# Key stacks waited for by head row, with all keys projected before the values

## What was changed

Keys of both blocks are projected ahead of the values, with the queries of block 0. Then come all eight value tiles (two of them now in T0 and T1), and one query tile of block 1. The other query tile of block 1 is projected between the first two scores. Key loads are counted per block and head row, and issued in another order. Slot s of the first four waits for its own head row in both blocks, and evictions into `pt` wait for the parts that they overwrite. `qk_parts` is laid out by block first.

```diff
-    KQ = [[(which, blk, m) for which in "kq" for m in range(KD)] for blk in range(NBLK)]
-    VT = [range(4 * blk, 4 * blk + 4) for blk in range(NBLK)]
+    KQ = [(which, blk, m) for blk in range(NBLK) for which in "kq" for m in range(KD)]
+    LAST_Q = KQ[-1]
+    FQ = P // HD
...
+        for key in KQ[:6]:
+            plan.add(key, ("R0", "R1")[key[2]] if key[0] == "k" else "VM"[key[2]])
+        for t in range(TT):
+            plan.add(("v", t), ("T0", "T1", "V", "M")[t % 4])
+        for key in KQ[6:]:
+            plan.add(key, "VM"[key[2]])
...
         def sync_heads(sp, p, b):
...
-            for blk in range(NBLK):
-                for m in range(KD):
-                    p.free_of(sp, ("k", blk, m))
-                for f in range(P // HD):
-                    for r, part in enumerate((HI, LO, HI)):
-                        sp.dma_start(k_heads[r * HD:(r + 1) * HD, :, f, blk * 512:(blk + 1) * 512].bitcast(F32),
-                                     qk_parts[f * HD:(f + 1) * HD, 1, blk, :, part, :].bitcast(F32)).then_inc(ks_in, 16)
-                if blk == 0:
-                    store_queries(sp, p, blk)
+
+            def load_keys(blk, f):
+                for r, part in enumerate((HI, LO, HI)):
+                    sp.dma_start(k_heads[r * HD:(r + 1) * HD, :, f, blk * 512:(blk + 1) * 512].bitcast(F32),
+                                 qk_parts[f * HD:(f + 1) * HD, blk, 0, :, part, :].bitcast(F32)).then_inc(ks_in[blk][f], 16)
+
+            for m in range(KD):
+                p.free_of(sp, ("k", 0, m))
+            load_keys(0, 0)
+            load_keys(0, 1)
+            store_queries(sp, p, 0)
+            load_keys(0, 2)
             sp.wait_ge(q_stored[0], 16 * KD * (b + 1))
             load_queries(sp, 0)
+            for m in range(KD):
+                p.free_of(sp, ("k", 1, m))
+            load_keys(1, 0)
+            load_keys(1, 1)
+            load_keys(0, 3)
+            load_keys(1, 2)
+            load_keys(1, 3)
             store_queries(sp, p, 1)
+
+        def keys_in(eng, b, blk, fs):
+            for f in fs:
+                eng.wait_ge(ks_in[blk][f], 48 * (b + 1))
...
         def pe_heads(pe, p):
...
+            for key in KQ[:6]:
+                pe_kq(pe, p, key)
+            for t in range(TT):
...
+            pe_kq(pe, p, KQ[6])
...
-            dve_kq_low(dve, heads[b + 1], b + 1, 0)
+            dve_kq_low(dve, heads[b + 1], b + 1, KQ[:6])
             last_moments(TT // 2 - 1)
-            dve_kq_low(dve, heads[b + 1], b + 1, 1)
+            dve_kq_low(dve, heads[b + 1], b + 1, KQ[6:7])
             last_norm(TT // 2 - 1)
...
+                            if s == 0:
+                                act_kq_high(act, p, LAST_Q)
                         if 1 <= s <= SLOTS:
                             u, h = divmod(s - 1, 4)
-                            if s - 1 == 2:
-                                act.wait_ge(ks_in, 16 * K_LOADS * (b + 1))
+                            if s - 1 == 0:
+                                keys_in(act, b, 0, range(FQ))
+                            if s - 1 == 4:
+                                keys_in(act, b, 1, range(FQ))
+                            if s - 1 == 6:
                                 act.wait_ge(q_stored[1], 16 * KD * (b + 1))
...
                     score(0)
                     score(1)
+                    dve_kq_low(dve, p, b, [LAST_Q])
...
-                            if s == 2:
-                                dve.wait_ge(ks_in, 16 * K_LOADS * (b + 1))
+                            if s == 1:
+                                keys_in(dve, b, 0, range(FQ))
+                            if s == 5:
+                                keys_in(dve, b, 1, range(FQ))
+                            if s == 6:
                                 dve.wait_ge(q_stored[1], 16 * KD * (b + 1))
...
-                        if s == 0:
-                            pe.wait_ge(ks_in, 16 * K_LOADS * (b + 1))
+                        if t == 0 and h < FQ:
+                            for blk in range(NBLK):
+                                keys_in(pe, b, blk, [h])
...
                     scores(0)
+                    pe_kq(pe, p, LAST_Q)
                     scores(1)
```

More of the change, by code:

```diff
@@ L213, in gated_graph_layers @@
         with ExitStack() as a:
-            qk_parts = a.enter_context(nc.sbuf_tensor("qk_parts", [P, 2, NBLK, KD, 2, 512], F32R))
+            qk_parts = a.enter_context(nc.sbuf_tensor("qk_parts", [P, NBLK, 2, KD, 2, 512], F32R))
         with ExitStack() as a:
@@ L294, in gated_graph_layers @@
         q_stored = [sem(f"q_stored{i}") for i in range(NBLK)]
-        ks_in = sem("ks_in")
+        ks_in = [[sem(f"ks_in{blk}_{f}") for f in range(FQ)] for blk in range(NBLK)]
         qs_in = [sem(f"qs_in{i}") for i in range(2)]
         y_out = sem("y_out")
-        K_LOADS = NBLK * (P // HD) * 3
         w_in = [sem(f"w_in{i}") for i in range(2)]
@@ L340, in store_queries @@
                 sp.dma_start(q_d[:, m * P:(m + 1) * P, blk * 512:(blk + 1) * 512].rearrange("h p s -> p h s"),
-                             qk_parts[:, 0, blk, m, :, :].bitcast(F32)).then_inc(q_stored[blk], 16)
+                             qk_parts[:, blk, 1, m, :, :].bitcast(F32)).then_inc(q_stored[blk], 16)
         def sync_heads(sp, p, b):
             k_heads = kstack.rearrange("p (m f) s -> p m f s", m=KD)
-            for blk in range(NBLK):
-                for m in range(KD):
-                    p.free_of(sp, ("k", blk, m))
-                for f in range(P // HD):
-                    for r, part in enumerate((HI, LO, HI)):
-                        sp.dma_start(k_heads[r * HD:(r + 1) * HD, :, f, blk * 512:(blk + 1) * 512].bitcast(F32),
-                                     qk_parts[f * HD:(f + 1) * HD, 1, blk, :, part, :].bitcast(F32)).then_inc(ks_in, 16)
-                if blk == 0:
-                    store_queries(sp, p, blk)
+            def load_keys(blk, f):
[8 more added lines that the diff above has]
+            load_keys(0, 2)
             sp.wait_ge(q_stored[0], 16 * KD * (b + 1))
             load_queries(sp, 0)
+            for m in range(KD):
[5 more added lines that the diff above has]
+            load_keys(1, 3)
             store_queries(sp, p, 1)
+        def keys_in(eng, b, blk, fs):
+            for f in fs:
+                eng.wait_ge(ks_in[blk][f], 48 * (b + 1))
         def linker(eng, signal, steps):
@@ L420, in dve_split1, with dve_kq_low @@
                       act_t[:, LO, k, blk * 512:(blk + 1) * 512])
[L422 to L429, removed]
+        def dve_kq_low(dve, p, b, keys):
+            for key in keys:
+                which, blk, m = key
+                side = "kq".index(which)
+                dve.wait_ge(kq_hi, 8 * b + KQ.index(key) + 1)
+                dve.scalar_tensor_tensor(qk_parts[:, blk, side, m, LO, :], p.room(key)[:, 0:512], col["b" + which][:, m:m + 1],
+                                         qk_parts[:, blk, side, m, HI, :].bitcast(F32), ALU.add,
                                          ALU.subtract).then_inc(p.free_sem(key), 1)
@@ L442, in act_affine1, with act_kq_high @@
                 to_tmp(act, p, ("z1", blk, k), ACT.Identity, 512, scale=col["g1"][:, k:k + 1], bias=col["b1n"][:, k:k + 1])
-        def act_heads(act, p):
[L445 to L453, removed]
+        def act_kq_high(act, p, key):
+            which, blk, m = key
+            p.full_of(act, key)
+            act.activation(qk_parts[:, blk, "kq".index(which), m, HI, :], p.room(key)[:, 0:512], ACT.Identity,
+                           bias=col["b" + which][:, m:m + 1]).then_inc(kq_hi, 1)
+        def act_heads(act, p):
+            for key in KQ[:6]:
+                act_kq_high(act, p, key)
+            for t in range(TT):
+                p.full_of(act, ("v", t))
+                act.activation(vtok[:, t, :], p.room(("v", t))[:, 0:D], ACT.Copy).then_inc(p.free_sem(("v", t)), 1)
+            act_kq_high(act, p, KQ[6])
         def mm3(pe, dst, lhs, rhs, first, last):
@@ L512, in pe_turn1, with pe_kq @@
             turn_rows(pe, p, "z1", lambda i: z[:, i, :], blk, lambda i: pe.wait_ge(z1_ready, TT * b + 4 * blk + i + 1))
-        def pe_heads(pe, p):
[L515 to L531, removed]
+        def pe_kq(pe, p, key):
+            which, blk, m = key
+            p.unit_clear(pe, key)
+            for k in range(KD):
+                pe.wait_ge(split_done, p.splits["z1", blk, k] + 1)
+                ins = mm3(pe, p.room(key)[:, 0:512], parts(w_at[which], k, slice(m * P, (m + 1) * P)),
+                          parts(act_t, k, slice(blk * 512, (blk + 1) * 512)), k == 0, k == KD - 1)
+            ins.then_inc(p.full_sem(key), 1)
+        def pe_heads(pe, p):
+            for key in KQ[:6]:
+                pe_kq(pe, p, key)
+            for t in range(TT):
+                key = ("v", t)
+                p.unit_clear(pe, key)
+                bias_rows(pe, p.room(key)[:, 0:D], "v")
+                for k in range(KD):
```

(10 more changed lines are left out.)

## What the kernel has to compute

```python
nx = _ln(x, ln1_g, ln1_b)
q = (nx @ wq + bq).reshape(b, s, H, HD).transpose(0, 2, 1, 3)
k = (nx @ wk + bk).reshape(b, s, H, HD).transpose(0, 2, 1, 3)
v = (nx @ wv + bv).reshape(b, s, H, HD).transpose(0, 2, 1, 3)
bias = jnp.where(adj_matrix > 0, 0.1 * edge_attr_matrix * adjf, -jnp.inf)[:, None]
scores = jnp.einsum('bhqd,bhkd->bhqk', q, k) / np.sqrt(HD) + bias
attn = jax.nn.softmax(scores, axis=-1)
out = jnp.einsum('bhqk,bhkd->bhqd', attn, v)
...
mlp = jax.nn.gelu(n2 @ w1 + b1, approximate=False) @ w2 + b2
return x1 + mlp
```

## Baseline

| | before |
|---|---|
| device time, median (lowest to highest) | 2529.81 us (2527.6 to 2531.95) |
| the profiled execution: own time, span | 2528.91 us, 2527.0 us |
| busy: TensorE, VectorE, ScalarE, GpSimd | 89%, 68%, 55%, 36% |
| DMA, mean over the span | 82 GB/s |
| scores' matmuls (line 1279) | 376.2 us busy, 110.9 us idle ahead of them |
| boundary of graphs 0 and 1, 371 to 383 us | TensorE 0.88 us busy of 12, granted clock 0.65, DMA share 0.85 |

### Its profile

The page is one execution under the profiler, slowest core; times in us unless marked ns, Lnnn a source line. Parts: engine busy times, 40 slices in busy tenths (PEclk is TensorE's granted clock), DMA queues, the critical chain, the costliest instruction groups (busy, mean ns, idle before and its releaser), DMA issues. The chain is left out here.

```text
span 2527.0 us, 56366 instructions
## 1 busy us (share of the span) xinstructions
PE 2258.8 (89%) x21512; PEld 1866.0 (74%) x21512; DVE 1716.7 (68%) x3776; ACT 1384.8 (55%) x2627; POOL 912.8 (36%) x1100
## 2 busy tenths in 40 slices
PE   3799988999799997999979999799997999979997
PEld 3577976778677886778867788677885769857796
DVE  5687557865588655886558865688556876658753
ACT  3686237853388433884248832587335873358732
POOL 1342163412544125341344313443144331534215
PEclk9899998999899998999989999899998999989999
DMA  7322232122311224212241122412124221141210
GB/s 244 105 58 109 63 82 90 46 109 72 111 52 54 101 72 118 58 41 101 74 118 58 39 101 76 128 45 73 74 69 129 60 108 51 47 138 46 107 51 19
DMA packets 181010, 208.33 MB, mean 82 GB/s; under 512 B 13529, under 2 KB 149474, under 8 KB 178402
## 3 DMA queue, kind: packets, MB, share of 16 engines
q1 hardware_dynamic: 180706, 204.29, 26.2%
HBM read 148.66 MB, written 30.41 MB: 71 GB/s over the span
## 5 line engine op out<-in xcount | busy, mean ns | idle before, releaser
L1179 DVE CUSTOM_DVE_ANT_0 psum<-psum,bias 128x1024 f32<-128x1024 f32 x512 | 629.4, 1231 | 282.2 <-PE psum L1279 280.2
L1085 ACT ACTIVATE prob<-psum,negmax 128x1024 f32<-128x1024 f32 x512 | 570.1, 1113 | 102.9 <-DVE negmax L1179 101.6
L1288 PE MATMUL psum<-ident,prob 128*128 128x128 f32 x4096 | 567.2, 282 | 6.3 <-DVE pt L1206 2.4
L1288 PEld LDWEIGHTS psum<-ident,prob 128*128 128x128 f32 x4096 | 450.3, 143 | 114.7 <-issue 113.2
L1096 ACT ACTIVATE pt<-psum 128x512 f32<-128x512 f32 x640 | 369.2, 596 | 216.7 <-PE psum L1288 216.3
L1279 PE MATMUL psum<-late_or_stacks 96*128 96x512 f32 x1024 | 376.2, 451 | 110.9 <-DMA late_or_stacks<-q_parts 95.2
L1301 PE MATMUL psum<-pt,vtok 128*32 128x128 f32 x8192 | 328.2, 278 | 27.6 <-ACT pt L1096 15.2
L1301 PEld LDWEIGHTS psum<-pt,vtok 128*32 128x32 f32 x8192 | 195.1, 109 | 205.5 <-issue 185.7
L438 ACT ACTIVATE tmp<-psum,cols 128x256 f32<-128x256 f32 (+1 forms) x384 | 196.4, 525 | 242.6 <-PE psum L459 114.0
L1206 DVE COPY pt<-psum 128x512 f32<-128x512 f32 x384 | 263.8, 687 | 10.2 <-PE psum L1288 10.2
L381 POOL TENSOR_SCALAR bias<-adj_i 128x1024 f32<-128x1024 int32 x64 | 234.4, 3663 | 62.1 <-DMA adj_i<-in_adj 31.7
(11 more groups left out here) (133 smaller groups left out, 4643.7 us busy)
## 6 DMA issues: line engine op xcount, KB each, us to landing
late_or_stacks<-late_weights SPq DMA_DIRECT2D x16, 2560.0 KB, 12.9
adj_i<-in_adj SPq DMA_DIRECT2D x64, 512.0 KB, 4.0
adj_i<-in_adj_t SPq DMA_DIRECT2D x64, 512.0 KB, 4.2
late_or_stacks<-qk_parts SPq DMA_DIRECT2D x192, 128.0 KB, 2.4
late_or_stacks<-q_parts SPq DMA_DIRECT2D x192, 128.0 KB, 2.6
q_parts<-qk_parts SPq DMA_DIRECT2D x32, 512.0 KB, 4.0
xin<-in_x SPq DMA_DIRECT2D x8, 1024.0 KB, 5.4
out_y<-x SPq DMA_DIRECT2D x64, 128.0 KB, 1.7
```

The lines of the kernel that those rows point to most:

```text
L1085: act.activation(prob[:, s % 2, :], p.room(("s", s)), ACT.Exp, bias=negmax[:, s:s + 1], scale=-1.0, accum_out=rowsum[:, s:s + 1]).then_inc ...
L1179: dve.tensor_tensor_reduce(p.room(("s", s)), p.room(("s", s)), bias[:, t % 2, :], -1.0, BIG, ALU.add, ALU.min, negmax[:, s:s + 1]).then_in ...
L1288: ins = pe.transpose(p.room(("t", s, i))[:, k * P:(k + 1) * P], prob[:, s % 2, (4 * i + k) * P:(4 * i + k + 1) * P], ident[:, :])
```

## A guess before measuring

The prediction took the DMA queue, not an engine, to bound the kernel before each first score. Score 0 starts 7 us earlier, 5.7 us stay per boundary, and 8 x 5.7 = 45 us give 2486 us, range 2472 to 2505.

## Timing with the edit

Faster: a run takes 1.6% less time than it did.

The changed kernel takes 2490.1 us (median, 2489.41 to 2490.37), against 2530.88 us for the kernel before in runs beside it: a ratio of 0.9837, with a 95% interval of 0.982 to 0.9854. The profiled execution spans 2488.6 us, 38.4 less than before.

The account below looks back on a forecast made before the run.

Parts of the forecast that it names:

- The queue bounds the boundary: Before each part's first score: the DMA queue, not an engine, is the limit; TensorE idles about 11 to 12 us.
- The wait for the query stores: In the DMA queue before score 0: waiting for the query stores to land takes 4.0 us before the queries are issued.
- Five groups of keys after the queries keep part of it back: After the query loads: later key groups delay score 3, so 5.7 of score 0's 7 us stay per boundary.
- Eight parts, the first a little less: Over the eight batch parts: 8 x 5.7 = 45 us gained, a little less in the first.
- the way to the other side: In the one in-order queue: late rows, queries and adjacency tiles stall vector work 6 us per part, about 2540 us; slower 0.03.
- The last query costs little where the engines wait: Last query projection: six matmuls, 1.4 us, and two evictions fall where engines wait for keys, and cost little.
- Keys of both blocks ahead of the values: In the projections: second values move out of the way of the first score; no separate size given.

## Looking back

### Why the prediction was right, and where its sum was off

**The main cause.** The kernel was predicted at 2486 us and takes 2490.1, with a gain of 40.8 us where 45 were forecast. The gain comes from starting the first score when its own head row and the queries are there, while one DMA queue still brings the other head rows: 15.81 us after the queue's first key load at the boundary of graphs 0 and 1, against 22.80 before the change. Both halves are needed. With the new queue order but score 0 waiting for all 24 key loads, the kernel took 2547.33 us, slower than before the change (ratio 1.0073). With the waits by head row but the queries loaded last, it took 2542.51 us (1.0046). In both, score 0 started 22.8 us after the queue's first key load, as before the change. Most of what these two lose against the kernel before is lost in the first graph, where an adjacency tile comes late (9.6 of 15.4 and 9.3 of 13.7 us between the profiled spans). In each of the six middle parts they lose 0.8 us.

**The queue bounds the boundary.** This was right. The prediction laid out the queue's work in order (nine key loads, two query stores, their landing, the queries, three more keys) and put score 0 about 15.5 us after the first key load, against 15.81 measured at the boundary of graphs 0 and 1. Nothing moved faster: a key load still lands in 2.4 us, and the queue issues as many. One reading was too narrow: before the change the wait ahead of the first score was 10.9 to 13.2 us in the eight parts (11.9 on average), not 11 to 12 in each.

**The wait for the query stores.** The queue issues the queries only when their stores have landed, since they read what the stores wrote. The prediction took 4.0 us for it, from the landing time, and reached 369 us for the queries only because a group of three key loads falls into these 4.0 us; listed one after the other its terms give 371. At the boundary of graphs 0 and 1 the trace shows that overlap: the stores are issued by 366.87, three key loads until 369.78, and the queries follow at 370.46, so the queue issued nothing for 0.68 us. The three loads behind the stores were not free of them, it seems: they took 2.87 us, 0.96 each, against 0.64 for the first six. The Trainium skill, "DMA: Bandwidth & Descriptors", section "Two DMAs through the same engine are not ordered", says that placing both transfers on the same queue is no substitute for having the issuing engine wait on the first one's semaphore. By that rule the wait must stay, and the trace shows that it costs 0.68 us when three independent loads stand ahead of it.

**Five groups of keys after the queries keep part of it back.** Right, and well sized. The keys of later head rows still arrive one after the other, so of the 7 us by which score 0 moved the prediction kept 5.7 us a part at score 5. Score 5 came 5.97 us earlier at the first boundary, and the six middle parts of the profiled execution are 5.64 us shorter on average (302.92 against 308.56 us), the last 6.48.

**Eight parts, the first a little less.** The prediction multiplied the 5.7 us by eight and took off a little for the first graph's part. This is the term that was mis-sized. The first part did not gain 5 us, it lost 2.05 (311.67 against 309.62). The prediction had named the mechanism as the way to the other side, for all parts: the one queue waits in order for the last queries' low part, and adjacency tiles come late. A tile does stall vector work, for the 6 us named there, but in the first graph alone and for another reason. There the second adjacency tile is loaded behind the last query store, while later graphs load it during the layer before. The load was issued only 1.05 us later than before the change; VectorE was ready for it 6.2 us sooner. VectorE stood 5.49 us for it and TensorE 6.28. The delay by the queue as the prediction had it shows in the two kernels with one half of the change alone, where this load is issued over 8 us later than before. With that one load moved ahead of the keys the kernel took 2480.5 us (ratio 0.9812), and the first part fell to 303.82 us, 5.8 less than before the change. Measured part by part, the changed kernel's gain adds up: 2.05 us lost, six times 5.64 and 6.48 gained, and 0.15 gained at the start, make the 38.4 us between the two profiled spans. Against the forecast of 45 that is some 7 us short, and the first part accounts for all of it. The medians of the device times differ by 40.8 us, so the forecast looks 2.4 us better by them; that much is scatter between executions.

**The last query costs little where the engines wait.** The prediction put the six matmuls between scores 0 and 1 at 1.4 us and took them to fall into waits. They took 2.5 us there, at the lower clock, and still seem to pay. With the last query projected ahead of score 0 the kernel took 2495.49 us (ratio 0.9858, interval 0.9841 to 0.9874, against 0.9837, 0.982 to 0.9854), and the middle parts lasted 304.00 us against 302.92. The intervals overlap, so the 0.2% are not certain. What is clear is the clock. In that run the granted clock from 11.1 to 30.1 us after the first key load was 0.64 to 0.73 in the seven later graphs, against 0.73 to 0.82, and the matmuls of score 3 took 1.2 us in all seven against two of seven. The Trainium skill, "TensorE: Matmul & The Clock Gate", section "What's actually happening", gives 1.2 GHz for a TensorE that stood idle and 2.4 GHz for a busy one. The trace agrees on the two levels: between scores 0 and 1, at a granted clock of 0.50, the projection's matmuls start 0.42 to 0.43 us apart, and ahead of the idle time, at 1.00, 0.23 us apart.

**Keys of both blocks ahead of the values.** The prediction gave this no price, only that it clears the way. It buys nothing that the runs show: with the old order of projections, and so no last query between the scores, the kernel took 2491.41 us (0.985), and its middle parts 303.97 us, as with the keys first and the last query early (304.00). At the boundary of graphs 0 and 1 the queue began its last 15 key loads 10.04 us after the first, as in the changed kernel with 10.03, because the keys of block 1 were ready by then in either order.

### What to carry to other kernels

When one queue feeds many small loads to a consumer that needs them one by one, order the queue by first use and let the consumer count them one by one; here either half alone gained nothing (2547.33 and 2542.51 us, against about 2530 before), and both together made the kernel 1.6% faster. After moving a consumer forward, list the other loads that it and the engines behind it meet soon after, above all in the first pass, where nothing was loaded ahead: one tile behind a store held TensorE for 6.28 us and cost the whole gain of its part. Independent matmuls placed into a short wait of TensorE may shorten what follows: here they raised its granted clock, and the kernel without them took 0.2% longer, which is within the noise of the ratios.

### What the runs showed of the hardware that was not expected

TensorE stood idle for 5.42 us before the first score, and its clock was at the lower level (0.50 granted) in the projection's six matmuls behind it. With these six matmuls of 512 columns between the first two scores the granted clock of the stretch that holds scores 0 to 5 was higher: 0.73 to 0.82 of full speed in the seven later graphs, against 0.64 to 0.73 without them. In the kernel with the old order of projections, where scores 0, 1 and 2 each waited 2.2 to 3.3 us for their keys at the boundary of graphs 0 and 1, the scores stayed at 1.19 to 1.20 us until score 4. So the matmuls that fill such waits may be worth more than their own time: over the seven later graphs score 5 came 1.0 us earlier with them on average, from one trace of either kernel.
